# First layer, query-key-value layer and attention of a two-block network, put into one block of engine programs

## The chip, the core and the metric

The kernel runs on one core of a Trainium2 chip. The core has five engines that run their own instruction streams and meet through semaphores: TensorE (PE in the rows; PEld is its weight load) for matrix products, VectorE (DVE), ScalarE (ACT), GpSimd (POOL), and SyncE (SP), which here only issues DMA transfers. Matrix products go to eight PSUM banks of 512 columns; everything else that is on the chip lies in SBUF. The metric is the device time of one execution, in microseconds (us).

## What is computed

The input `x` has 16 sequences (batches) of 512 tokens with 128 features. Four layers follow each other, each as `x = x + layernorm(layer(layernorm(x)))`. Only the first two matter here; the first layer is a linear recurrence over the tokens, and the second begins with causal attention:

```python
# layer 1
u = jnp.einsum('bld,nd->bln', x, B)
_, h = jax.lax.associative_scan(combine, (aa, u), axis=1)   # h[t] = A * h[t-1] + u[t]
y = jnp.einsum('bln,on->blo', h, W) + b
# layer 2, first part: 16 heads of 8
h = _rms(x, n1_w)
q = _rms(heads(wq), qn_w)
k = _rms(heads(wk), kn_w)
v = heads(wv)
scores = jnp.einsum('bhqd,bhkd->bhqk', q, k) * HD ** (-0.5)
attn = jax.nn.softmax(jnp.where(causal, scores, -jnp.inf), axis=-1)
ao = jnp.einsum('bhqk,bhkd->bhqd', attn, v)  # then @ wo.T, masked, added to x
```

After it come four experts with a router, a spectral state-space layer and a SwiGLU layer.

## The kernel before

The kernel is a list of phases, `PHASES` (L2021): `first_layer`, `qkv_layer`, `attention_layer`, `expert_layer`, `spectral_and_swiglu_layers`. Each phase allocates its own SBUF tiles and semaphores, opens one `nc.Block()` and writes one program for each engine into it. At the end of a block all five engines meet at a barrier, and none begins the next block's program before the last has arrived. `X` (the running activations) and `XL` stay in SBUF for all batches; everything is done in tiles of 128 tokens, four tiles to a batch.

**`first_layer`** (L255) works in eight couples of two batches. For each couple DVE takes the statistics of `X` (`x_stats`), POOL turns them into scale and offset (`invert_x`), ACT normalises into `XL`, PE transposes and projects, DVE runs the recurrence (`scan`, L330), PE makes the output `y` in a bank (`output`, L454), DVE takes the statistics of `y` (`y_stats`, L297 on a bank), POOL inverts them (`invert_y`, L358), ACT normalises them into `XL` (`normalise_y`, L406), and POOL adds `XL` to `X` (`add`, L373). The order of these steps on each engine is written out in the loops at L339, L375, L417 and L458. POOL's last steps are `invert_y(7)`, `add(6)`, `add(7)`; DVE's last are `scan(7)` and `y_stats(7)`; PE's last is `output(7)`.

**`qkv_layer`** (L499) is a software pipeline over the 16 batches. `Pipeline.step(s)` (L89) runs on one engine, for each of its stages, the batch that is due in step `s`. For batch `b`: DVE takes statistics (`x_stats`, L150 to L565); POOL computes the two reciprocal roots (`invert`, L606) and writes the normalised activations to `XL` (`normalise`, L618 and L620, which sets `q_xl_ready`); DVE makes `h` (L574); PE transposes it (L672); ACT copies it (L634); PE projects to q, k and v (L679 to L683); DVE copies v with its column of ones into `v1` (`take_v`, L584, L585); the q and k vectors are normalised (PE L691, ACT L648 to L651, DVE L590, L591) and split into three bf16 parts (ACT `high` L656, DVE `leave` L598, ACT `mid` L660, POOL `low` L612). SP stores the parts and `v1` to DRAM (L534, L528) and loads the first two batches' heads for attention (`load_first`, L537). SP's last act is to wait for all stores (L548). DVE's program begins with four memsets (L553 to L557), three of which write the ones and zeros of `v1`.

**`attention_layer`** (L772) runs over batches; the list `order_of_work` (L719) sets the order on every engine. Before the scores of a batch come the maxima for its softmax: PE computes q times k with the mask (L899, L912), DVE reduces (L1028), POOL splits the maxima (L1080 to L1088), PE transposes them (L983), ACT copies them (L1015), SP writes them into rows of `Q` (`shift`, L841), and only then PE computes the scores (L892), ACT the exponentials into the tiles `E` (L1001), POOL zeroes the upper triangle (L1071) and PE multiplies by v (L953). Each batch has two halves of eight heads, each with one such `shift`. DVE's program begins with a memset of the bank for the products with v (L1021), and PE waits for it before anything else (L858). ACT begins with `round_weights` (L208) and POOL with `weight_remainders` (L220), which prepare expert weights.

## Time and profile before

| | us |
|---|---|
| median of 3 runs | 1469.67 (1469.58 to 1470.67) |
| time of the profiled execution | 1471.32 |
| span of the profiled execution | 1469.5 |
| busy in the span: PE | 1217.8 (83%) |
| busy in the span: DVE | 1137.7 (77%) |
| busy in the span: ACT | 930.4 (63%) |
| busy in the span: POOL | 632.7 (43%) |

The profile is of one execution. All start times in it count from the start of the span. The first layer takes 0 to 87 us of it, the query-key-value layer 87 to 240, attention 241 to about 770, and the experts and the last two layers the rest. In the rows, an entry in brackets is the time for which the engine was idle before, and the instruction whose end released it; "PEq L275" and "PEq L522" stand for PE's sequencer at the end of a block, that is, for the barrier. Names are the program's: `s_` tiles belong to the first layer, `q_` tiles to the query-key-value layer, `a_` tiles to attention.

### The profile page before, as it was taken

The page shows a single profiled execution, that of the slowest core. Times are in us where ns is not written, and L with a number is a line of the kernel's source. Part 1 is how long each engine was busy: PE and PEld are TensorE (multiplying, and loading weights), DVE is VectorE, ACT ScalarE, POOL GpSimd, SP SyncE. Part 2 cuts the span into 40 slices and gives each one's busy share as a digit, 9 for nine tenths or more (in the row PEclk, how much of TensorE's full clock was granted, in tenths as well). Part 3 has the DMA queues.
Part 4 walks back from the last instruction along what each step waited for, and adds up shares of the span by engine and source line. Part 5 has one row for each costly group of instructions (what it writes and reads, how often), then busy time and mean ns, then how long its engine had stood idle before and what let it go on. Part 6 is the DMA issues. An engine that isn't in the chain of part 4 may idle for free. (4 is left out here: it accounts for less than half of the span.)

```text
span 1469.5 us, 34652 instructions
## 1 busy us (share of the span) xinstructions
PE 1217.8 (83%) x10376; PEld 795.5 (54%) x10376; DVE 1137.7 (77%) x3626; ACT 930.4 (63%) x1847; POOL 632.7 (43%) x842
## 2 busy tenths in 40 slices
PE   5747773899999999999987999999999476157996
PEld 3433331444455545445436888888888222046885
DVE  7858766898898999879816788888887768895773
ACT  7837663587778778778774655555555573066663
POOL 5768763343344344434333132232232540076764
PEclk9969896799999999999997999999999686557999
DMA  8003553012222212212100000000000000000111
GB/s 219 2 18 129 207 185 109 21 63 67 65 74 69 65 60 69 73 60 69 42 2 1 1 1 1 1 0 0 0 1 1 1 1 1 0 1 1 35 30 51
DMA packets 49424, 66.02 MB, mean 45 GB/s; under 512 B 6451, under 2 KB 38966, under 8 KB 49334
## 3 DMA queue, kind: packets, MB, share of 16 engines
q1 hardware_dynamic: 49334, 64.94, 13.7%
q8 instruction: 42, 0.69, 0.2%
q14 instruction: 48, 0.39, 0.1%
HBM read 40.28 MB, written 23.86 MB: 44 GB/s over the span
## 5 line engine op out<-in xcount | busy, mean ns | idle before, releaser
L1028 DVE TENSOR_REDUCE a_neg<-bank 128x1 f32<-128x512 f32 (+3 forms) x768 | 409.5, 594 | 58.0 <-PE bank L912 47.7
L1001 ACT ACTIVATE a_E<-bank 128x512 f32<-128x512 f32 (+2 forms) x768 | 355.8, 531 | 108.5 <-PE bank L892 108.0
L1071 POOL TENSOR_SCALAR_AFFINE_SELECT a_E<-a_E 128x512 f32<-128x512 f32 x256 | 162.2, 634 | 264.8 <-ACT a_E L1001 255.4
L899 PE MATMUL bank<-K,Q 48*128 48x512 bf16 (+3 forms) x1024 | 166.3, 313 | 26.3 <-DVE bank L1021 17.2
L892 PE MATMUL bank<-Q,K 51*128 51x256 bf16 (+3 forms) x1024 | 171.4, 307 | 14.1 <-DMA Q<-a_shiftT 11.5
L953 PE MATMUL bank<-a_E,V 128*18 128x512 f32 (+3 forms) x2048 | 178.4, 442 | 1.8 <-issue 1.3
L912 PE MATMUL bank<-maskb,identb 64*128 64x128 bf16 x2048 | 147.6, 223 | 0.0
L912 PEld LDWEIGHTS bank<-maskb,identb 64*128 64x128 bf16 x2048 | 114.4, 99 | 36.9 <-issue 5.9
L1244 ACT ACTIVATE e_G<-bank 128x512 f32<-128x512 f32 x112 | 65.4, 599 | 74.0 <-PE bank L1199 74.0
L892 PEld LDWEIGHTS bank<-Q,K 51*128 51x128 bf16 x1024 | 53.9, 94 | 106.3 <-ACT a_E L1001 79.1
L899 PEld LDWEIGHTS bank<-K,Q 48*128 48x128 bf16 x1024 | 56.8, 95 | 91.5 <-DVE a_neg L1028 45.9
L1214 PEld LDWEIGHTS bank<-down,e_H 128*128 128x128 f32 x768 | 93.1, 191 | 3.9
L1279 POOL TENSOR_TENSOR X<-X,e_z 128x512 f32<-128x512 f32 (+1 forms) x16 | 24.6, 1538 | 163.8 <-DVE e_z L1397 163.8
L1214 PE MATMUL bank<-down,e_H 128*128 128x96 f32 x768 | 92.1, 273 | 0.0
L165 DVE TENSOR_TENSOR e_G_part<-e_G,e_G_part 128x512 fp32r<-128x512 f32 x80 | 68.8, 874 | 12.6 <-ACT e_G_part L1246 10.0
L1382 DVE SCALAR_TENSOR_TENSOR XL<-bank,e_wts,XL 128x96 f32<-128x96 f32 (+1 forms) x256 | 63.4, 309 | 10.1 <-PE bank L1214 5.8
L953 PEld LDWEIGHTS bank<-a_E,V 128*18 128x18 f32 x2048 | 41.2, 97 | 44.7 <-issue 17.4
L1269 POOL TENSOR_TENSOR e_pr<-e_euler,e_part 128x16 f32<-128x16 f32 x16 | 46.4, 2901 | 38.3 <-DVE e_part L1334 38.3
L1244 ACT ACTIVATE e_H<-bank 128x512 f32<-128x512 f32 x64 | 34.8, 596 | 37.2 <-PE bank L1199 37.2
L1518 ACT ACTIVATE s_A<-bank 128x512 f32<-128x512 f32 x48 | 28.6, 597 | 45.4 <-PE bank L1551 45.3
L1790 POOL TENSOR_TENSOR s_rstd<-s_ve,minus_half 128x8 f32<-128x8 f32 x8 | 13.4, 1679 | 97.9 <-DVE s_ve L1747 97.8
L691 PE MATMUL bank<-q_sq,const 128*128 128x512 f32 x64 | 38.7, 737 | 19.6 <-ACT q_sq L641 19.6
(292 smaller groups left out, 2770.2 us busy)
## 6 DMA issues: line engine op xcount, KB each, us to landing
qk_parts<-q_parts SPq DMA_DIRECT2D x16, 768.0 KB, 4.5
v_ones<-q_v SPq DMA_DIRECT2D x16, 432.0 KB, 5.4
V<-v_ones SPq DMA_DIRECT2D x16, 432.0 KB, 5.4
Q<-qk_parts SPq DMA_DIRECT2D x64, 96.0 KB
K<-qk_parts SPq DMA_DIRECT2D x64, 96.0 KB
X<-in_x SPq DMA_DIRECT2D x8, 512.0 KB, 7.1
Q<-qk_parts SPq DMA_DIRECT2D x64, 64.0 KB
K<-qk_parts SPq DMA_DIRECT2D x64, 64.0 KB
```

The lines of the kernel that those rows point to most:

```text
L165: return ops.tensor_tensor(dst, src, high.bitcast(F32), ALU.subtract)
L892: return nc.tensor.matmul(bank_of(("score", g, 2 * k + x, 0))[:, at:at + wide], K[rows, p, h // 2, kt * P:(kt + 1) * P], Q[rows, p, h // 2 ...
L899: return nc.tensor.matmul(bank_of(("max", g, 2 * k + x, 0))[:, at:at + wide], Q[rows, mp, h // 2, qt * P:(qt + 1) * P], K[rows, mp, h // 2 ...
L912: return nc.tensor.matmul(bank_of(("max", g, 2 * k + x, 0))[:, at:at + P], identb[rows, n, :], maskb[rows, n, :], start=False, stop=(n == 1))
L953: last = nc.tensor.matmul(pv_bank[32 * j:32 * j + 2 * (HD + 1), kt * P:T], value_columns(g, j, kt, p), E[g % 2][kt][:, j, :], start=(kt == ...
L1001: nc.scalar.activation(E[g % 2][kt][:, heads[0]:heads[-1] + 1:2, :], bank_of(("score", g, 2 * k + x, 0))[:, 0:len(heads) * wide].rearrange ...
L1028: nc.vector.tensor_reduce(out=neg[:, 1 - p, qt, x, pair:pair + nh], in_=bank_of(("max", g, 2 * k + x, 0))[:, 0:nh * wide].rearrange("p (h ...
L1071: nc.gpsimd.affine_select(out=E[g % 2][kt][:, :, 0:P], in_=E[g % 2][kt][:, :, 0:P], compare_op=ALU.is_ge, fill=0.0, base=0, pattern=[[0, G ...
L1214: last = nc.tensor.matmul(out_bank[n_out % 2][:, t * WIDE:(t + 1) * WIDE], hid[MOE_LAST[e]][:, k, t * P:(t + 1) * P], down[:, e, k, :], st ...
L1244: last = nc.scalar.activation(dst[:, c, :], up_banks[n % 2][c][:, :], ACT.Silu if name == "e1a" else ACT.Gelu)
L1269: nc.gpsimd.tensor_tensor(pr[:, :, :].rearrange("p t e -> p (t e)"), euler[:, :], part[:, :, :].rearrange("p t e -> p (t e)"), ALU.pow).th ...
L1382: last = nc.vector.scalar_tensor_tensor(acc, out_bank[n_out % 2][:, t * WIDE:(t + 1) * WIDE], wts[:, t, e:e + 1], acc, ALU.mult, ALU.add)
```

## The change

The three phases become one, `first_qkv_and_attention_layers`, with one block. Each layer's function now returns its five engine programs, and each engine runs them one behind the other. The two barriers between the layers are gone, and the waits that they stood for are written out as semaphores. Four things move with that:

- **Tiles.** All three layers' tiles are alive at once, so `lent_tiles` allocates one set, and the first layer's tiles and attention's `E`, `outT`, `ao` and `aoT` are laid over the query-key-value layer's tiles. The first layer's PSUM banks are renumbered, so that the next layer's first transposes don't fall on the last outputs.
- **First boundary, DVE and POOL.** DVE runs step 0 of its query-key-value pipeline (the statistics of batch 0) between `scan(7)` and `y_stats(7)`. POOL runs steps 0 and 1 (`invert(0)`, `normalise(0)`, `invert(1)`) between `add(6)` and `add(7)`.
- **Memsets.** The three memsets of `v1`, which now holds first-layer tiles, move from the start of DVE's program to `take_v` of batch 0.
- **Waits.** In place of the barriers: `x_stats(b)` waits for the `add` of its couple, PE's first projection for the last `normalise_y` (the banks), PE's attention for the last `qn_ready`, and ACT's attention, behind `round_weights`, for the last `low` and for all stores. SP's waits for the weights and the stores stay.

```diff
-def first_layer(nc, io, X, XL, const, ident, minus_half, bank, sb, sem, scratch, w, attn):
+def first_layer(nc, io, X, XL, const, ident, minus_half, bank, sb, sem, scratch, w, attn, lent, handed, qkv):
...
-    xT, h = sb("s1_xT", [P, 4, T]), sb("s1_h", [P, 4, T])
+    xT, h = (lent[x][:, :, :, :].rearrange("p a c t -> p (a c) t") for x in ("rest", "qn"))
...
-    xT_bank, u_bank, y_bank = bank[0:2], bank[2:4], bank[4:8]
+    xT_bank, u_bank, y_bank = bank[6:8], bank[4:6], bank[0:4]
+    handed.update(added=added, z_ready=z_ready, weights_in=weights_in, weights=16 * len(list(weight_loads(w, io))))
...
                 if step >= 2:
                     scan(step - 2)
+            if step == COUPLES + 1:
+                qkv["vector"](dve).step(0)
...
                 if 3 <= step < COUPLES + 3:
                     invert_y(step - 3)
+            if step == COUPLES + 3:
+                qkv["gpsimd"](pool).steps(0, 2)
                 if step >= 4:
                     add(step - 4)
...
-            nc.vector.memset(cols[:, 3:4], RMS_EPS)
-            columns = v1[:, :, :, :, :].rearrange("p a t n c -> p (a t n) c")
-            nc.vector.memset(columns[:, :, HD + 1:2 * (HD + 1)], 0.0)
-            nc.vector.memset(columns[:, :, HD:HD + 1], 1.0)
-            nc.vector.memset(columns[:, :, 3 * HD + 2:3 * HD + 3], 1.0).then_inc(filled, 1)
+        dve.wait_ge(handed["weights_in"], handed["weights"])
+        nc.vector.memset(cols[:, 3:4], RMS_EPS).then_inc(filled, 1)
...
                 b = 2 * i + p
+            dve.wait_ge(handed["added"], b // 2 + 1 if isinstance(b, int) else COUPLES)
...
                 dve.wait_ge(v_ready, 2 * i + p + 1)
+            if isinstance(i, int) and i == p == 0:
+                columns = v1[:, :, :, :, :].rearrange("p a t n c -> p (a t n) c")
+                nc.vector.memset(columns[:, :, HD + 1:2 * (HD + 1)], 0.0)
+                nc.vector.memset(columns[:, :, HD:HD + 1], 1.0)
+                nc.vector.memset(columns[:, :, 3 * HD + 2:3 * HD + 3], 1.0)
...
+            if isinstance(i, int) and i == p == 0:
+                pe.wait_ge(handed["weights_in"], handed["weights"])
+                pe.wait_ge(handed["z_ready"], COUPLES)
...
-    E = [[sb(f"a_E{gb}{kt}", [P, GROUP, T - P * kt]) for kt in range(NT)] for gb in range(2)]
+    places = [[("sq", 0), ("rest", 0), ("h", 0), ("rest", GROUP * (T - P))], [("qn", 0), ("parts", 0), ("hT", 0), ("parts", GROUP * (T - P))]]
+    E = [[part_of(*places[gb][kt], GROUP * (T - P * kt)).rearrange("p (j q) -> p j q", j=GROUP) for kt in range(NT)] for gb in range(2)]
...
             pe.wait_ge(prepared, 1)
+        pe.wait_ge(handed["qn_ready"], B)
...
             round_weights(nc, act, w, rounded)
+        act.wait_ge(handed["low_ready"], B)
+        for stored in handed["stored"]:
+            act.wait_ge(stored, B // 2 * 16)
...
+    with nc.Block() as block:
...
+        @block.vector
+        def _(dve):
+            first[1](dve)
+            begun["vector"](dve).rest(1)
+            attention[1](dve)
+
+        @block.gpsimd
+        def _(pool):
+            first[2](pool)
+            begun["gpsimd"](pool).rest(2)
+            attention[2](pool)
...
-PHASES = [first_layer, qkv_layer, attention_layer, expert_layer, spectral_and_swiglu_layers]
+PHASES = [first_qkv_and_attention_layers, expert_layer, spectral_and_swiglu_layers]
```

**POOL at the first boundary.** The next rows are POOL's from the last `invert_y` on, before the change; what stands in brackets is the semaphore that an instruction waits for.

```order
L358 TENSOR_TENSOR s_rstd<-s_ve,minus_half 128x8 [waits s1_var2]
L359 TENSOR_SCALAR s_minus_mean<-s_moments 128x8
L361 TENSOR_TENSOR s_offset<-s_minus_mean,s_rstd 128x8
L373 TENSOR_TENSOR X<-X,XL 128x1024 [waits s1_z_ready] x2
L275 UNCONDITIONAL_BRANCH
L602 UNCONDITIONAL_BRANCH [waits barrier_Pool_Activation_PE_DVE_SP_gather]
L606 TENSOR_TENSOR q_rstd<-q_ve,minus_half 128x8 [waits q_var]
L618 TENSOR_TENSOR XL<-X,q_moments 128x512 [waits q_rstd]
L620 TENSOR_TENSOR XL<-XL,q_rstd 128x512
L606 TENSOR_TENSOR q_rstd<-q_ve,minus_half 128x8 [waits q_var]
L618 TENSOR_TENSOR XL<-X,q_moments 128x512 [waits q_rstd]
```

And the same place of POOL after the change; the first layer's small tiles now bear the name of the tile under them, `q_v`.

```order
L358 TENSOR_TENSOR q_v<-q_v,minus_half 128x8 [waits s1_var2]
L359 TENSOR_SCALAR q_v<-q_v 128x8
L361 TENSOR_TENSOR q_v<-q_v 128x8
L373 TENSOR_TENSOR X<-X,XL 128x1024 [waits s1_z_ready]
L607 TENSOR_TENSOR q_rstd<-q_ve,minus_half 128x8 [waits q_var]
L619 TENSOR_TENSOR XL<-X,q_moments 128x512 [waits q_rstd]
L621 TENSOR_TENSOR XL<-XL,q_rstd 128x512
L607 TENSOR_TENSOR q_rstd<-q_ve,minus_half 128x8 [waits q_var]
L373 TENSOR_TENSOR X<-X,XL 128x1024 [waits s1_z_ready]
L619 TENSOR_TENSOR XL<-X,q_moments 128x512 [waits q_rstd]
L621 TENSOR_TENSOR XL<-XL,q_rstd 128x512
```

The last `add` has moved behind two `invert` and one `normalise` of the next layer, and the barrier between them is gone.

**DVE at the first boundary.** DVE's rows from `scan(7)` on, before the change:

```order
L330 SCALAR_TENSOR_TENSOR s_h<-s_A,bank 128x512 [waits s1_y_ready,s1_u_ready] x2
L297 BN_STATS s_stats<-bank 128x6 [waits s1_y_ready]
L297 BN_STATS s_stats<-bank 128x6 x7
L300 BN_AGGR s_moments<-s_stats 128x2 x8
L302 TENSOR_SCALAR s_ve<-s_moments 128x8
L275 UNCONDITIONAL_BRANCH
L551 UNCONDITIONAL_BRANCH [waits barrier_Pool_Activation_PE_DVE_SP_release]
L553 MEMSET qkv_cols 128x1
L555 MEMSET q_v 128x64x9
```

After the change, with the same start:

```order
L329 SCALAR_TENSOR_TENSOR q_qn<-s_A,bank 128x512 [waits s1_y_ready,s1_u_ready] x2
L553 MEMSET qkv_cols 128x1 [waits s1_weights_in]
L150 BN_STATS q_stats<-X 128x6 [waits q_xl_ready,s1_added]
L150 BN_STATS q_stats<-X 128x6 x3
L153 BN_AGGR q_moments<-q_stats 128x2 x4
L560 TENSOR_SCALAR q_ve<-q_moments 128x4
L562 TENSOR_SCALAR q_ve<-q_moments 128x4
L296 BN_STATS q_v<-bank 128x6 [waits s1_y_ready]
L296 BN_STATS q_v<-bank 128x6 x7
L299 BN_AGGR q_v<-q_v 128x2 x8
L301 TENSOR_SCALAR q_v<-q_v 128x8
L150 BN_STATS q_stats<-X 128x6 [waits q_xl_ready,s1_added]
```

The statistics of batch 0 now stand ahead of those of the last couple's output, and the statistics of batch 1 right behind them.

**DVE at the second boundary.** DVE's last rows of the query-key-value layer and first of attention, before the change:

```order
L591 SCALAR_TENSOR_TENSOR q_qn<-bank,qkv_cols,q_sq 128x512
L598 TENSOR_TENSOR q_rest<-q_qn,q_parts 128x1024 [waits q_low_ready,q_high_ready]
L522 UNCONDITIONAL_BRANCH
L1019 UNCONDITIONAL_BRANCH [waits barrier_Pool_Activation_PE_DVE_SP_release]
L1021 MEMSET bank 128x512
L1028 TENSOR_REDUCE a_neg<-bank 128x1 [waits a_max_ready,a_nparts]
```

After the change:

```order
L593 SCALAR_TENSOR_TENSOR q_qn<-bank,qkv_cols,q_sq 128x512
L600 TENSOR_TENSOR q_rest<-q_qn,q_parts 128x1024 [waits q_low_ready,q_high_ready]
L1032 MEMSET bank 128x512
L1039 TENSOR_REDUCE a_neg<-bank 128x1 [waits a_max_ready,a_nparts]
```

The memset that PE waits for follows DVE's last `leave` with nothing between. PE's first attention product waits for it, for the heads of batch 0 and for the last `qn_ready`.

## Rows read from the trace of the kernel before

**Rows 1.** Busy time by window: window, length, PE, PEld, DVE, ACT, POOL busy; clock; DMA; GB/s

```profile
230.00:240.00 10.00, 0.00 (x0) 0.00 (x0) 1.93 (x1) 2.06 (x2) 4.01 (x2) 0.50 0.46 157
```

**Rows 2.** Timeline at the first boundary: start, length, engine, line, operation [idle before <- releaser]

```profile
74.85 1.93 PE L454 MATMUL bank<-s_WT,s_h 128*128 128x128 f32 x8
76.83 1.68 DVE L297 BATCH_NORM_STATS2 s_stats<-bank 128x6 f32<-128x128 f32 x8 [4.26 <-PE bank L454]
...
81.74 2.34 POOL L373 TENSOR_TENSOR X<-X,XL 128x1024 f32<-128x1024 f32 x1
...
84.79 2.34 POOL L373 TENSOR_TENSOR X<-X,XL 128x1024 f32<-128x1024 f32 x1 [0.71 <-ACT XL L406]
...
87.50 0.06 DVE L553 MEMSET qkv_cols<- 128x1 f32 x1 [8.04 <-PEq L275]
87.66 0.54 DVE L555 MEMSET q_v<- 128x576 f32 x1
...
88.28 0.23 DVE L150 BATCH_NORM_STATS2 q_stats<-X 128x6 f32<-128x128 f32 x1
...
89.94 1.70 POOL L606 TENSOR_TENSOR q_rstd<-q_ve,minus_half 128x8 f32<-128x8 f32 x1 [2.81 <-DVE q_ve L565]
...
91.76 2.57 DVE L574 TENSOR_SCALAR q_h<-X,q_moments,q_rstd 128x128 f32<-128x128 f32 x4 [0.17 <-POOL q_rstd L606]
...
94.38 1.12 PE L672 MATMUL bank<-const,q_h 128*128 128x128 f32 x4 [17.60 <-DVE q_h L574]
```

**Rows 3.** The same view, first two batches of the query-key-value layer

```profile
96.84 1.04 POOL L620 TENSOR_TENSOR XL<-XL,q_rstd 128x512 f32<-128x512 f32 x1
...
101.85 0.43 DVE L584 COPY q_v<-bank 128x256 f32<-128x256 f32 x1 [3.12 <-PE bank L683]
...
104.23 1.64 POOL L606 TENSOR_TENSOR q_rstd<-q_ve,minus_half 128x8 f32<-128x8 f32 x1 [2.45 <-DVE q_ve L565]
104.32 1.12 DVE L574 TENSOR_SCALAR q_h<-X,q_moments,q_rstd 128x128 f32<-128x128 f32 x4 [0.16 <-issue]
...
106.73 0.60 PE L672 MATMUL bank<-const,q_h 128*128 128x128 f32 x4
```

**Rows 4.** Timeline at the second boundary: last instructions of one layer, first of the next

```profile
231.04 1.93 DVE L598 TENSOR_TENSOR q_rest<-q_qn,q_parts 128x1024 f32<-128x1024 f32 x1 [1.12 <-ACT q_parts L656]
...
233.00 1.06 ACT L660 ACTIVATE q_parts<-q_rest 128x1024 bf16<-128x1024 f32 x1 [1.99 <-DVE q_rest L598]
234.13 2.12 POOL L612 TENSOR_TENSOR q_parts<-q_rest,q_parts 128x1024 bf16<-128x1024 f32 x1 [2.25 <-ACT q_parts L660]
240.62 0.48 DVE L1021 MEMSET bank<- 128x512 f32 x1 [7.65 <-PEq L522]
...
241.16 0.61 PE L899 MATMUL bank<-K,Q 48*128 48x512 bf16 x2 [17.19 <-DVE bank L1021]
```

**Rows 5.** Busy time by half microsecond: the last transfer of the query-key-value layer ends

```profile
239.50:240.00 0.50, 0.00 (x0) 0.00 (x0) 0.00 (x0) 0.00 (x0) 0.00 (x0) 0.50 0.06 16
```

**Rows 6.** Timeline, attention's first batch: first work of POOL and ACT that is waited for

```profile
256.08 0.21 POOL L1080 CAST a_nb<-a_neg 128x32 bf16<-128x32 f32 x1 [4.26 <-DVE a_neg L1028]
...
262.93 0.59 ACT L1015 ACTIVATE a_shiftT<-bank 24x512 bf16<-24x512 f32 x1 [17.48 <-PE bank L983]
```

**Rows 7.** Busy time by window: granted clock (third number from the end) at two changes

```profile
102.00:104.00 2.00, 2.00 (x8) 1.17 (x7) 1.85 (x12) 0.69 (x1) 0.00 (x0) 0.91 0.26 107
...
340.00:350.00 10.00, 8.34 (x102) 4.22 (x100) 6.04 (x12) 5.66 (x14) 3.78 (x10) 0.83 0.37 100
```

**Rows 8.** Timeline of the DMA queue: transfers that open each half batch of attention

```profile
291.78 1.59 SPq L841 DMA_DIRECT2D Q<-a_shiftT  x2
...
337.56 1.60 SPq L841 DMA_DIRECT2D Q<-a_shiftT  x2
...
355.24 1.59 SPq L841 DMA_DIRECT2D Q<-a_shiftT  x2
...
715.47 1.60 SPq L841 DMA_DIRECT2D Q<-a_shiftT  x2
```

1132 lines of the change are left out of this document (579 added, 553 removed).

## The prediction, made before the changed kernel ran

> **What bounds the kernel now.** I read the busy times by window first, to find where no engine works. Most of the span has PE or DVE near full; the window from 230 to 240 us is the emptiest of the first 320: PE 0.00, DVE 1.93, ACT 2.06 and POOL 4.01 us busy in 10, while the DMA engines work at 0.46 [rows 1]. Next I read the timeline at both ends of the query-key-value layer, and there the idle time in brackets: PE waits 17.60 us for its first transpose [rows 2] and 17.19 us for its first attention product [rows 4], and DVE 8.04 and 7.65 us for the barriers. No engine is the bound at these two places. What ends last is a chain through all of them, with a barrier across it. So the question is what each barrier holds back that could run, and how long the chain is without it. Durations are those of the profiled execution, and the sum is made against its time, 1471.32 us; that is 1.65 above the median of 1469.67, which I take as a spread that both kernels have. The bound for "same" is 0.2%, 2.9 us, about what this kernel's measurement can tell from no change.
>
> **First boundary.** Before, the chain is: POOL `add(6)` (to 84.08), `add(7)` (84.79 to 87.13), barrier, DVE's memset at 87.50 and first statistics at 88.28, POOL's root of batch 0 at 89.94 for 1.70 us, DVE's `h` of batch 0 at 91.76 for 2.57, PE's transpose at 94.38 [rows 2]. After, DVE's statistics of batch 0 stand between `scan(7)` and `y_stats(7)`. The latter sat idle 4.26 us before 76.83, until PE's last output ended [rows 2]. The moved work is 89.94 - 88.28 = 1.66 us at most, plus the 0.06 memset, and is covered; if it weren't, it would delay `y_stats(7)` and everything behind by its own 1.7. It needs only `add(0)`, long done. POOL then takes `add(6)` to 84.08 and the root of batch 0 at once, to 84.08 + 0.04 + 1.70 = 85.82. DVE is free (it ended its first-layer work before 81.74, when the last output's roots were made), has the statistics of batch 1 behind it, and starts `h` at about 85.94 instead of 91.76. Gain: 5.8 us.
>
> Does all that follows move by 5.8? PE's transpose does, to 88.6, and its projection waits for `normalise_y(7)`, whose end before was what released `add(7)` at 84.79 less a fraction [rows 2]: free. POOL has the `add(7)` of 2.34 us still to do, now between `invert(1)` and `normalise(1)`. From 85.82 on it does `normalise(0)` (before: within 89.94 + 1.70 = 91.64 to about 93.95, so 2.3), `invert(1)` (1.65), `add(7)` (2.34), `normalise(1)` (2.3), and ends that at 94.4. Before, `normalise(1)` ended at 96.84 + 1.04 = 97.88 [rows 3], so POOL alone moves by 3.5. Who waits for that? DVE's statistics of batch 3, by `q_xl_ready`. They come behind DVE's `take_v` of batch 0 at 101.85, which moves with PE to 96.1 [rows 3], so POOL is 1.7 us early, and DVE leads again. POOL's root of batch 3 had waited 2.45 us for DVE [rows 3]; that idle time is what takes up the `add`. The three memsets now stand in `take_v(0)`: 0.54 us for the large one [rows 2], 0.8 at most for all, since DVE had spent 88.28 - 87.50 = 0.78 on all four. They push `h` of batch 2 from 104.32 + 1.12 = 105.44 to 106.2 in the old times, and PE takes it at 106.73 [rows 3]: covered with 0.5 to spare, and worth up to 0.8 if that cover is gone. The added waits of `x_stats` on `s1_added` are on a semaphore that has long arrived. The trace has no row for such a wait; between nothing and 0.1 us each for 16 batches that is at most 1.6 on DVE, which in this layer is not the bound, and I take 0. Value for this boundary 5.8, bounds 3.5 (POOL leads) and 6.
>
> **Second boundary.** Before, DVE ends its last `leave` at 231.04 + 1.93 = 232.97; ACT ends `mid` at 234.06, POOL `low` at 236.25 [rows 4], and the last store is under way until about 239.8 [rows 5]. SP waits for that store, and so does the barrier, and so DVE's memset at 240.62 and PE's first product at 241.16 [rows 4]. After, the memset follows the `leave`: 233.02 instead of 240.62, gain 7.6. PE has been idle since before 230 [rows 1], its heads of batch 0 were loaded many batches ago, and the last `qn_ready` came ahead of `leave`. So PE starts at 233.6.
>
> What is late next? ACT must now wait for the last store by itself, and behind that wait are queued `copy_shift` and all exponentials. But `round_weights` stands ahead of it, and the first `copy_shift` came at 262.93 after 17.48 us idle [rows 6]. It moves to 262.93 - 7.6 = 255.3 in the old times, and the store is done at 239.8: 15 us of cover. POOL's `weight_remainders` start 7.1 us earlier with ACT (234.06 against 241.15, where ACT was the barrier's next), 0.5 less than DVE moves. POOL's first work that is waited for, at 256.08, had 4.26 us idle before it [rows 6], so 0.5 is covered. SP's stores wait ahead of its `shift` and is as well covered as ACT's. DVE's first maxima now run beside POOL's `low`; DVE's `leave` took 1.93 us where it overlapped POOL. Two us of such overlap at that rate, against nothing, is at most 0.7; DVE's maxima read PSUM, and I take 0. Value 7.6, bounds 6.9 and 7.7.
>
> **Tiles and banks.** The new places of `E`, `outT` and the rest change no instruction's shape. No row shows the price of an address. I take 0. From both sides I bound it by what runs of one kernel differ by, 1.1 us.
>
> **Sum.** 5.8 + 7.6 = 13.4. 1471.32 - 13.4 = 1457.9 for a profiled execution, and 1469.67 - 13.4 = 1456.3 us as median.
>
> **TensorE's clock.** It was at half (1.2 GHz) from before the first boundary until about 102.2, after PE had been busy again since 94.38, and then full (2.4 GHz): the window from 102 shows 0.91 [rows 7]. After the change PE is still idle from 74.85 + 1.93 = 76.8 to 88.6 at the first boundary, and from before 230 to 233.6 at the second, so I expect half clock at both starts as before, and no gain. But single falls in the middle of full load cost something: the window from 340 shows 0.83 [rows 7], and the half batch of attention around it took 355.24 - 337.56 = 17.68 us, where the three before 337.56 took 15.26 each [rows 8]. From 291.78 to 715.47 there are 27 half batches, 15.69 us each in the mean [rows 8], so all excess over 15.26 is 11.6 us. With 2.4 us for one that is some five falls.
>
> The Trainium skill, page "TensorE: Matmul & The Clock Gate", section on the HAM clock gate, says that the window over which activity is judged is free-running and does not restart with the kernel. By that rule a kernel moved by 13.4 us does not take its clock changes with it: falls can go or come at other batches. If they all moved along, the time is 1456.3; by the rule it is that with one, two or three falls more or fewer. No row of this trace tells these apart.
>
> **Rivals.**
> - *Falls of the clock change in number.* Two more or two fewer at 2.4 us: 1461.1 or 1451.5. For it: some five in 27 half batches show one, though all do the same work. Against a large effect: the three runs lie within 1.1 us.
> - *POOL leads at the first boundary*, its gain only 3.5: 1458.6. For it: `add(7)` now stands in the middle of POOL's work. Against: the 2.45 us idle [rows 3].
> - *The second boundary's gain isn't there, because something in attention's start still waits for the last store*: 1469.67 - 5.8 = 1463.9. The change would then not do what it says at the place where it is worth most. Against it: PE's first row waits for nothing of SP's.
> - *Slower.* Attention's half batches become long ones. At the start of each, PE waits for the `shift` transfer; where that wait and a fall of the clock meet, a half batch costs 2.4 more. It outweighs the gain from 13.4 / 2.4 = 6 further long half batches on, and is slower by 2.9 from 7; with 10 more it gives 1456.3 + 24 = 1480.3. Against it: the queue's transfers and their order in the loop are the same, and only some five were long before.
>
> **Chances.** Forecast 0.60, clock 0.22 (either side), POOL 0.08, store 0.05, slower 0.03, and 0.02 that what is won at the two boundaries is lost again before the end of attention, within 2.9 us of before. The range takes in the clock and POOL cases and the bounds. Its low end has two falls fewer and the 1.1 of the tiles: 1456.3 - 4.8 - 1.1 = 1450.4. Its high end has both boundaries at their lower bounds, 3.5 + 6.9 = 10.4, the 1.1 and the 1.6 of the added waits: 1469.67 - 10.4 + 1.1 + 1.6 = 1462.0, which holds two falls more as well. Faster by over 0.2%: 0.60 + 0.22 + 0.08 + 0.05 = 0.95, of which I move 0.01 to slower for the unpriced addresses: 0.94. Same 0.02, slower 0.04.
>
> **What would show it.** Right: DVE's `h` of batch 0 starts near 85.9 and PE's transpose near 88.6; `q_rest` of the last batch ends near 227.2, the memset follows it within 0.1, and PE's first attention product comes near 227.8; the first half batch of attention's loop starts 13.4 earlier than 291.78; the layers after attention are only moved. Wrong: POOL's `normalise(1)` is followed by a DVE that had waited for it; ACT or SP shows an idle time that a DMA transfer ends in front of the first `copy_shift`; the number of half batches of more than 17 us differs from before.

## The result, and the profile after

| | before | after |
|---|---|---|
| median, us | 1469.68 (1469.58 to 1470.67, 4 runs) | 1458.42 (1456.48 to 1461.59, 4 runs) |
| profiled execution, us | 1471.32 | 1457.32 |
| its span, us | 1469.5 | 1455.6 |
| TensorE's mean granted clock | .905 | .911 |

The ratio is 0.9911, with an interval of 0.9886 to 0.9936: 13.1 us less, between 9.4 and 16.8. The ratio and its interval are the measurement's own estimate; the two medians by themselves are 11.3 us apart, and the spans of the two profiled executions 13.9. The prediction was 13.4 less, and 1456.3 us as median.

The timeline of the changed kernel at the first boundary (start, length, engine, line, operation, in brackets the idle time before it and who ended it) answers to [rows 2, 3]. The first layer's small tiles bear the name of the tile they lie over.

```profile
74.20 0.29 DVE L150 BATCH_NORM_STATS2 q_stats<-X 128x6 f32<-128x128 f32 x1
...
74.92 2.35 POOL L373 TENSOR_TENSOR X<-X,XL 128x1024 f32<-128x1024 f32 x1 [1.01 <-ACT XL L407]
...
75.60 1.70 DVE L560 TENSOR_SCALAR q_ve<-q_moments 128x4 f32<-128x4 f32 x1
...
76.61 1.16 PE L454 MATMUL bank<-q_v,q_qn 128*128 128x128 f32 x8
77.81 1.68 DVE L296 BATCH_NORM_STATS2 q_v<-bank 128x6 f32<-128x128 f32 x8 [0.45 <-PE bank L454]
...
81.79 0.17 DVE L560 TENSOR_SCALAR q_ve<-q_moments 128x4 f32<-128x4 f32 x1
...
82.72 2.35 POOL L373 TENSOR_TENSOR X<-X,XL 128x1024 f32<-128x1024 f32 x1
...
85.02 1.67 POOL L607 TENSOR_TENSOR q_rstd<-q_ve,minus_half 128x8 f32<-128x8 f32 x1
...
86.73 2.66 DVE L571 TENSOR_SCALAR q_h<-X,q_moments,q_rstd 128x128 f32<-128x128 f32 x4 [4.70 <-POOL q_rstd L607]
...
89.44 1.12 PE L672 MATMUL bank<-const,q_h 128*128 128x128 f32 x4 [11.67 <-DVE q_h L571]
...
90.61 2.34 POOL L373 TENSOR_TENSOR X<-X,XL 128x1024 f32<-128x1024 f32 x1
...
94.09 1.09 POOL L621 TENSOR_TENSOR XL<-XL,q_rstd 128x512 f32<-128x512 f32 x1
...
96.29 0.54 DVE L580 MEMSET q_v<- 128x576 f32 x1 [0.77 <-PE bank L686]
...
97.59 0.86 DVE L150 BATCH_NORM_STATS2 q_stats<-X 128x6 f32<-128x128 f32 x4
...
99.29 1.64 POOL L607 TENSOR_TENSOR q_rstd<-q_ve,minus_half 128x8 f32<-128x8 f32 x1 [0.19 <-DVE q_ve L562]
```

The statistics of batch 0 start at 74.20, before the last output is there; `add(6)` ends at 85.07, the root follows at once, and PE's transpose is at 89.44. From the end of `add(6)` to the transpose it is 4.37 us now, where it was 10.30 [rows 2]. PE's idle time there fell from 17.60 to 11.67. The last row is POOL's root of batch 3: the 2.45 us that POOL waited for DVE [rows 3] are 0.19, so the late `add(7)` has nearly filled them, and DVE still leads. The row at 94.09 is the end of POOL's `normalise(1)`; it is done at 95.18, 2.4 us before DVE takes the statistics of batch 3 at 97.59, which need it.

The moved statistics took longer than they had in their old place. DVE was busy with them from 74.20 to 77.37, 3.17 us, because one instruction of 0.17 us (81.79) took 1.70 (75.60). It ran beside POOL's `add(5)` and ended with it, at 77.30 and 77.27. The last couple's statistics had 0.45 us of idle time left before them, and still waited only for PE.

At the second boundary, where [rows 4, 6] were read:

```profile
225.85 1.93 DVE L600 TENSOR_TENSOR q_rest<-q_qn,q_parts 128x1024 f32<-128x1024 f32 x1 [1.12 <-ACT q_parts L657]
...
226.72 4.76 SPq L534 DMA_DIRECT2D qk_parts<-q_parts  x2
...
227.88 0.48 DVE L1032 MEMSET bank<- 128x512 f32 x1
228.42 0.61 PE L909 MATMUL bank<-K,Q 48*128 48x512 bf16 x2 [9.65 <-DVE bank L1032]
...
228.94 2.13 POOL L613 TENSOR_TENSOR q_parts<-q_rest,q_parts 128x1024 bf16<-128x1024 f32 x1 [2.25 <-ACT q_parts L661]
...
243.35 0.21 POOL L1090 CAST a_nb<-a_neg 128x32 bf16<-128x32 f32 x1 [3.92 <-DVE a_neg L1039]
...
250.36 0.59 ACT L1027 ACTIVATE a_shiftT<-bank 24x512 bf16<-24x512 f32 x1 [17.31 <-PE bank L993]
```

The memset follows the last `leave` with 0.10 between, where 7.65 lay before [rows 4]. The stores and POOL's `low` now run beside attention. ACT's first `copy_shift` came after 17.31 us idle that PE's products ended, not a transfer; POOL's first work had 3.92 left of its 4.26 [rows 6]. No row shows an instruction that waited for the last store.

The whole span in milestones of the two profiled executions, in us (the first `scan(7)` is the last couple's scan; a shift is the transfer that opens a half batch of attention, [rows 8]):

| stretch | before | after | difference |
|---|---|---|---|
| start to `scan(7)` | 70.23 | 71.94 | +1.71 |
| to the first transpose | 24.15 | 17.50 | -6.65 |
| to the last `leave` | 136.66 | 136.41 | -0.25 |
| from there to the memset | 9.58 | 2.03 | -7.55 |
| to the first shift | 22.92 | 23.16 | +0.24 |
| to the first half batch of the loop | 28.24 | 29.55 | +1.31 |
| its 27 half batches | 423.69 | 420.98 | -2.71 |
| from there to the end of the span | 754.0 | 754.0 | 0 |

Each milestone is the start of what it names. The two boundaries give 14.2 us less; the other rows add up to 0.3 more. The three largest of them, +1.71, +1.31 and -2.71, lie where the granted clock differs. The first goes with the number of falls ahead of it: in the fourteen traces of this document `scan(7)` starts at 70.2 to 71.0 us in the eight with one fall, at 71.4 to 72.0 in the five with two, and at 72.7 in the one with three. Windows of the changed kernel (window, length, busy time of PE, PEld, DVE, ACT, POOL, granted clock, DMA share, GB/s):

```profile
50.00:60.00 10.00, 8.48 (x39) 6.01 (x38) 8.96 (x51) 8.20 (x23) 8.35 (x8) 0.83 0.00 1
60.00:70.00 10.00, 8.28 (x44) 5.97 (x43) 6.13 (x28) 7.96 (x22) 6.70 (x8) 0.89 0.00 1
...
249.20:253.20 4.00, 2.55 (x20) 1.11 (x20) 3.19 (x7) 0.59 (x1) 0.00 (x0) 0.50 0.01 3
...
330.00:340.00 10.00, 8.45 (x97) 3.76 (x100) 6.16 (x12) 5.79 (x14) 3.79 (x10) 0.83 0.26 81
...
690.00:700.00 10.00, 8.12 (x91) 3.17 (x86) 5.40 (x11) 4.44 (x11) 3.15 (x9) 0.83 0.20 70
```

The first two hold two stretches at half clock (1.2 GHz) in the first layer, within 50 to 55 and 67 to 72, where the kernel before had one, within 58 to 62. The last two hold the only falls in attention's loop; before had three, at 344, 378 and 624. And before had one rise in attention's first batch, 21 us behind the memset, where the changed kernel, in the third window above, stayed at half:

```profile
262.00:266.00 4.00, 2.12 (x22) 0.92 (x20) 3.46 (x8) 0.59 (x1) 0.00 (x0) 0.90 0.02 6
```

The shifts of the changed kernel, at the places of [rows 8]:

```profile
280.59 1.59 SPq L851 DMA_DIRECT2D Q<-a_shiftT  x2
...
325.83 1.60 SPq L851 DMA_DIRECT2D Q<-a_shiftT  x2
...
343.67 1.59 SPq L851 DMA_DIRECT2D Q<-a_shiftT  x2
...
682.10 1.60 SPq L851 DMA_DIRECT2D Q<-a_shiftT  x2
...
701.57 1.60 SPq L851 DMA_DIRECT2D Q<-a_shiftT  x2
```

The half batch with the fall at 334 took 17.84 us, the last one of the loop, with the fall at 692, 19.47. In the traces without a fall there the last takes 17.4 to 17.5, and 17.9 in one, early2's.

### The profile page after: what moved, and what is told of

The parts are those of the page before. It is cut to its first block and busy times, and to the rows that moved or that the text cites. A ratio compares the mean times of both kernels' runs of the same rounds, so it can differ in the third digit from the quotient of the medians.

```text
span 1455.6 us, 34644 instructions
## 1 busy us (share of the span) xinstructions
PE 1215.6 (84%) x10376; PEld 793.8 (55%) x10376; DVE 1141.7 (78%) x3626; ACT 930.9 (64%) x1847; POOL 631.9 (43%) x842
## 3 DMA queue, kind: packets, MB, share of 16 engines
q1 hardware_dynamic: 49334, 64.94, 13.9%
## 5 line engine op out<-in xcount | busy, mean ns | idle before, releaser
L902 PE MATMUL bank<-Q,K 51*128 51x256 bf16 (+3 forms) x1024 | 171.0, 306 | 14.4 <-DMA Q<-a_shiftT 11.9
L1013 ACT ACTIVATE q_rest<-bank 128x384 f32<-128x384 f32 (+1 forms) x192 | 73.7, 458 | 26.8 <-PE bank L902 26.7
L1013 ACT ACTIVATE q_sq<-bank 128x512 f32<-128x512 f32 x128 | 69.5, 594 | 30.9 <-PE bank L902 30.8
L1013 ACT ACTIVATE q_qn<-bank 128x512 f32<-128x512 f32 x128 | 69.5, 594 | 28.6 <-PE bank L902 28.6
L1013 ACT ACTIVATE q_parts<-bank 128x384 f32<-128x384 f32 (+1 forms) x192 | 74.9, 474 | 5.9 <-PE bank L902 5.9
L1081 POOL TENSOR_SCALAR_AFFINE_SELECT q_hT<-q_hT 128x512 f32<-128x512 f32 x32 | 20.3, 634 | 83.2 <-ACT q_hT L1013 83.2
L1859 POOL TENSOR_TENSOR s_rstd<-s_ve,minus_half 128x8 f32<-128x8 f32 x8 | 13.4, 1679 | 98.2 <-DVE s_ve L1816 98.1
```

The source lines that it names most:

```text
L902: return nc.tensor.matmul(bank_of(("score", g, 2 * k + x, 0))[:, at:at + wide], K[rows, p, h // 2, kt * P:(kt + 1) * P], Q[rows, p, h // 2 ...
L1013: nc.scalar.activation(E[g % 2][kt][:, heads[0]:heads[-1] + 1:2, :], bank_of(("score", g, 2 * k + x, 0))[:, 0:len(heads) * wide].rearrange ...
```

## The experiments

Each was measured beside the kernel before on the same chip. Medians of the kernel before differ by chip and by series, 1468.5 to 1478.5, so kernels are compared by differences within one series. As above, the ratios in the tables are estimates of their own, and differ from the quotient of two medians by up to 0.0014. The theory of the prediction is that each boundary gives what its chain holds back, about 6 and 7.5 us, and that falls of the clock move freely; the rivals are those of the prediction, and one formed from the first result: that the spread after (5 us in 4 runs, against 1.1) is a property of the changed kernel.

### The changed kernel again, and each boundary held back

`again` is the changed kernel unaltered. In `hold_second` DVE waits where the second barrier stood, and ACT's first work of attention too:

```diff
+        dve.wait_ge(handed["low_ready"], B)
+        for stored in handed["stored"]:
+            dve.wait_ge(stored, B // 2 * 16)
         nc.vector.memset(pv_bank[:, :], 0.0).then_inc(prepared, 1)
...
-        round_weights(nc, act, w, rounded)
         act.wait_ge(handed["low_ready"], B)
         for stored in handed["stored"]:
             act.wait_ge(stored, B // 2 * 16)
+        round_weights(nc, act, w, rounded)
```

In `hold_first` the first boundary is as before, with a semaphore in the barrier's place:

```diff
-            if step == COUPLES + 1:
-                qkv["vector"](dve).step(0)
...
+        dve.wait_ge(added, COUPLES)
+        qkv["vector"](dve).step(0)
...
-            if step == COUPLES + 3:
-                qkv["gpsimd"](pool).steps(0, 2)
             if step >= 4:
                 add(step - 4)
...
+        qkv["gpsimd"](pool).steps(0, 2)
```

with `v1`'s memsets back at the start of the layer, and ACT waiting for the last `add`. `add_ahead` is the last part alone: POOL's `steps(0, 2)` behind `add(7)`, DVE's as in the changed kernel. That one prices where `add(7)` stands.

> The changed kernel once more, unaltered, to see how far its runs spread and where. Theory A (the gain is 6.0 us at the first boundary and 7.5 at the second, and the rest of a run's time is where TensorE's clock falls): in the trace the first attention product comes 7.5 to 7.6 us after the place it would have from the first boundary, as in the first profile of the changed kernel (DVE's last leave 225.85 + 1.93, memset 227.88), and the median is 1457 to 1460; half batches of attention over 16.5 us stand at other batches than in the first profile. Rival (the spread is of the chip, not of the clock): the long half batches stand at the same batches, and the kernel before spreads as far in the same rounds, over 3 us.

> The changed kernel with the second boundary closed again: DVE's memset and ACT's round_weights wait for the last low and for all stores, as the barrier made them; the first boundary stays open. Theory A: DVE's memset comes 7.5 us later against its last leave, and the kernel is 7.5 us slower than the changed one, about 1466, so 4 to 6 faster than before. Rival (attention's start was paced by something else, and the early start is given back inside attention): it takes the time of the changed kernel, within 2.

> The changed kernel with the first boundary closed again: DVE's step 0, POOL's steps 0 and 1 and ACT's table load come after all eight adds, and the memsets of v1 stand at the start again. Theory A: h of batch 0 begins 5.8 to 6.0 us later against add(6) than in the changed kernel, and the kernel takes 1458.4 + 6 = about 1464. Rival (the query-key-value layer is paced by its stores, and takes up an early start): it takes the time of the changed kernel within 2, and the two boundaries together give no more than the second alone.

> The changed kernel with POOL's add(7) ahead of the next layer's steps 0 and 1 instead of behind them. Theory A (POOL is the engine that leads at the first boundary): POOL takes its root of batch 0 at the end of add(7), 3.1 us later against add(6) (0.7 of waiting and 2.34 for the add), and the kernel is about 3 us slower than the changed one, 1461.5. Rival (some other wait, on the bank or on ACT, leads there): no difference, 1458.4 within 1.

| | median, us (runs) | ratio to before (interval) |
|---|---|---|
| before | 1468.50 (1462.97 to 1475.88, 20) | |
| again | 1453.89 (1450.08 to 1458.15, 6) | 0.9898 (0.9871 to 0.9925) |
| hold_second | 1462.07 (1456.02 to 1468.62, 11) | 0.9952 (0.9931 to 0.9973) |
| hold_first | 1459.93 (1455.95 to 1463.13, 9) | 0.9938 (0.9916 to 0.9960) |
| add_ahead | 1457.60 (1455.59 to 1460.34, 6) | 0.9922 (0.9898 to 0.9946) |

(A twelfth run of hold_second took 2886.56 us and is left out; with it the median is 1462.24.)

All four were expected about 4 us higher than they came out, since the expectations added to the first median, 1458.4; `again` took 1453.89 where 1457 to 1460 was expected. The differences between them are what the theory speaks of.

Timeline of hold_second:

```profile
223.81 1.93 DVE L600 TENSOR_TENSOR q_rest<-q_qn,q_parts 128x1024 f32<-128x1024 f32 x1 [1.12 <-ACT q_parts L657]
...
233.06 0.48 DVE L1035 MEMSET bank<- 128x512 f32 x1 [7.33 <-DMA qk_parts<-q_parts]
233.60 0.61 PE L909 MATMUL bank<-K,Q 48*128 48x512 bf16 x2 [16.87 <-DVE bank L1035]
```

From the last `leave` to the memset it is 9.25 us, in the changed kernel 2.03: the second boundary is worth 7.2 in the trace, and 8.2 between the medians. The row names what ends the wait: the last store, `qk_parts<-q_parts`. The barrier only passed it on; against 9.58 with a barrier, the barrier itself cost 0.3.

Timeline of hold_first, and then of add_ahead:

```profile
85.23 2.34 POOL L373 TENSOR_TENSOR X<-X,XL 128x1024 f32<-128x1024 f32 x1 [0.71 <-ACT XL L406]
87.63 0.06 DVE L552 MEMSET qkv_cols<- 128x1 f32 x1 [7.73 <-POOL X L373]
...
94.49 1.11 PE L671 MATMUL bank<-const,q_h 128*128 128x128 f32 x4 [17.26 <-DVE q_h L574]
```

```profile
86.41 2.34 POOL L373 TENSOR_TENSOR X<-X,XL 128x1024 f32<-128x1024 f32 x1 [0.71 <-ACT XL L406]
88.71 1.67 POOL L606 TENSOR_TENSOR q_rstd<-q_ve,minus_half 128x8 f32<-128x8 f32 x1
90.41 2.66 DVE L570 TENSOR_SCALAR q_h<-X,q_moments,q_rstd 128x128 f32<-128x128 f32 x4 [7.75 <-POOL q_rstd L606]
```

From `scan(7)` to the first transpose: 23.05 in hold_first, 21.15 in add_ahead, 17.50 in the changed kernel. So of the first boundary's 5.6 us, moving `add(7)` back gives 3.65, and having DVE's statistics early 1.9. The medians say 3.7 for `add_ahead` and 6.0 for `hold_first`. The rival by which POOL leads with a gain of 3.5 is out: in `add_ahead` POOL has done the same work by the end of `normalise(1)` as in the changed kernel, but for 0.71 us of waiting ahead of `add(7)`, so if POOL led from there, the two would lie within a microsecond. The spread is no property of the changed kernel: before spread by 12.9 us in 20 runs, and `again` by 8.

The loop of `again`, in the windows where the changed kernel had its first fall:

```profile
330.00:340.00 10.00, 9.33 (x145) 4.81 (x141) 8.41 (x16) 7.49 (x17) 4.09 (x11) 1.00 0.33 98
```

No fall, and none in the whole of attention's loop, with instructions that are the same to the last one. Attention from first to last shift took 458.93, against 465.17 in the first trace. That is 6.2 us between two executions of one kernel. The two half batches with falls account for 4.6 of them (17.84 - 15.3 and 19.47 - 17.4), the one ahead of the loop for 0.6 (29.55 - 28.97); the rest wasn't followed up. The prediction quotes from the Trainium skill (page "TensorE: Matmul & The Clock Gate", section on the HAM clock gate) that the window over which activity is judged is free-running. That falls come and go between two executions of one kernel fits this.

### Filling PE's wait, and going further at both boundaries

What makes the clock fall in a full loop? One theory was that a fall needs PE's wait for the shift at the start of a batch, so that filling it would end the falls. `filler` puts four products, whose result the next one overwrites, ahead of that wait. They need the bank, so the wait for the bank moves ahead too:

```diff
+                n_heads = len(SCORE_PAIRS[k][1])
+                wait_for_bank(("score", g, 2 * k, 0), *around)
+                if k == 0 and g == 0:
+                    for n in range(FILLERS):
+                        nc.tensor.matmul(bank_of(("score", 0, 0, 0))[:, 0:T], K[0:ROWS, p, 0, 0:P], Q[0:ROWS, p, 0, 0:T], start=True, stop=True)
                 if k == 0 and g % 2 == 0:
                     pe.wait_ge(shift_in[g // 2], counted(32 * (b + 1)))
-                n_heads = len(SCORE_PAIRS[k][1])
-                wait_for_bank(("score", g, 2 * k, 0), *around)
```

`early2` carries the idea of the change further at the first boundary: PE waited 11.67 us there, and POOL's roots of batch 0 don't need the last couple at all.

```diff
+            if step == COUPLES + 2:
+                qkv["gpsimd"](pool).step(0)
             if 3 <= step < COUPLES + 3:
                 invert_y(step - 3)
...
-            if step == COUPLES + 3:
-                qkv["gpsimd"](pool).steps(0, 2)
-            if step >= 4:
+            if 4 <= step < COUPLES + 2:
                 add(step - 4)
...
+        qkv["gpsimd"](pool).steps(1, 4)
+        add(COUPLES - 2)
+        qkv["gpsimd"](pool).step(4)
+        add(COUPLES - 1)
```

ACT's table load moves ahead of `normalise_y(7)` with it. `early2_mem` does the same at the second boundary, the memset of the bank before the last `leave` and not behind it:

```diff
-        nc.vector.memset(pv_bank[:, :], 0.0).then_inc(prepared, 1)
...
-            begun["vector"](dve).rest(1)
+            qkv_dve = begun["vector"](dve)
+            qkv_dve.depth -= 2
+            qkv_dve.rest(1)
+            dve.drain()
+            nc.vector.memset(common["bank"][7][:, :], 0.0).then_inc(handed["prepared"], 1)
+            qkv_dve.steps(B + 4, B + 5)
             attention[1](dve)
```

and `early2_mem_fill` has the four products too.

> The changed kernel, with four extra products of 512 columns into the bank of the first scores of each batch, ahead of PE's wait for the shift transfer; their result is overwritten. They fill the wait of up to 1.7 us at which PE stands idle once in a batch. Theory C (the long half batches of attention come from falls of TensorE's clock that follow this idle time): no fall of the clock between the second and the last batch, no half batch over 16.5 us but the last, and attention's loop takes 458 to 459 us from the first shift to the last, as in the best trace so far, where the first profile of the changed kernel took 465.2; the time is then 2 to 4 us under the changed kernel's median of all its runs, 1455.7. Rival (the falls don't hang on this idle time): falls and long half batches as before, and the time is up by what the four products cost where the wait was shorter than they are, 16 x 0.3 = 5 us.

> The changed kernel with POOL's work at the first boundary in another order: the root of batch 0 ahead of invert_y(7), normalise and roots of batches 0 to 3 right behind it, and add(6) and add(7) behind those and behind the roots of batch 4; ACT's table load ahead of normalise_y(7). Theory A (POOL leads there, and behind it ACT's last normalise_y): the first projection begins 15.3 us after scan(7) instead of 19.5, and the kernel is 4.2 us faster than the changed one. Rival (the adds that are put off push the query-key-value pipeline later on, or its stores pace it): 0 to 1 us faster.

> early2, and DVE's memset of the bank for the products with v moved ahead of the last leave, so that PE can begin attention's first products while DVE still does that. Theory A (the chain at the second boundary is leave, memset, first product, first maximum): DVE's first maximum comes right behind the last leave instead of 1.5 us later, and the kernel is 1.4 us faster than early2, within what the runs can tell. Rival (something later in the start of attention leads, POOL's remainders or ACT): no change in the time from the last leave to the first shift, 25.2 us.

> early2_mem with the four extra products of filler. Theory A and C together: about 1455.7 - 4.2 - 1.4 - 3 = 1447. If the rival to C holds, about 1455.

| | median, us (runs) | ratio to before (interval) |
|---|---|---|
| before | 1478.53 (1471.21 to 1481.88, 11) | |
| filler | 1464.15 (1462.78 to 1469.85, 6) | 0.9917 (0.9892 to 0.9942) |
| early2 | 1456.45 (1447.54 to 1461.66, 7) | 0.9864 (0.9841 to 0.9887) |
| early2_mem | 1455.39 (1453.36 to 1457.68, 6) | 0.9853 (0.9829 to 0.9876) |
| early2_mem_fill | 1456.90 (1453.85 to 1460.94, 6) | 0.9859 (0.9834 to 0.9884) |

The group of PE's first products of a half batch, in the changed kernel and then in filler (the last number is its idle time that the shift's transfer ended):

```profile
L902 PE MATMUL bank<-Q,K 51*128 51x256 bf16 (+3 forms) x1024 | 171.0, 306 | 14.4 <-DMA Q<-a_shiftT 11.9
```

```profile
L903 PE MATMUL bank<-Q,K 51*128 51x256 bf16 (+3 forms) x1024 | 174.9, 306 | 9.4 <-DMA Q<-a_shiftT 4.6
```

The wait was filled, 11.9 to 4.6 us, and the kernel got no faster: attention took 469.5 us, with one fall, at 691; `early2_mem_fill`, with falls at 422 and 692, took 471.28 where `early2_mem`, with one at 608, took 464.48. That does not refute the theory, for the products did not fill every wait. What stands ahead of each fall is in the traces, here of the changed kernel's at 334 and of filler's at 691:

```profile
333.03 0.44 PE L902 MATMUL bank<-Q,K 51*128 51x384 bf16 x2 [1.55 <-DMA Q<-a_shiftT]
```

```profile
692.72 0.60 PE L933 MATMUL bank<-Q,K 48*128 48x512 bf16 x1 [3.20 <-issue]
```

In fourteen traces attention's loop has 17 falls. Fourteen begin at the end of a wait of 1.19 to 1.89 us for the shift, or within 2 us behind it. The other three stand at the loop's last half batch, where PE is idle for 1.3 us in most traces, without a releaser in the profile, and was for 1.85, 2.93 and 3.20 in these; early2's 1.85 had no fall. No fall of the loop comes without such an idle time. But of 70 waits for the shift of 1 us or more, 56 had no fall behind them, one of 1.78 us among them. In filler two such waits were left (five in the changed kernel) and no fall stood behind either; of the four left in `early2_mem_fill` one, of 1.26 us, had the fall at 422. So a wait or another idle time of PE came before every fall that was seen, and what decides which of them bring one stays open. A kernel without any of these waits was not run.

The products themselves cost more than they saved: filler's 26 half batches ahead of the last took 403.07 us, against 397.96 in `again`, neither with a fall; the rest of the 10.6 us between the two attentions is 1.5 ahead of the loop and 4.0 in the last half batch, with its idle 3.20 and its fall.

Timeline of early2:

```profile
75.71 1.67 POOL L613 TENSOR_TENSOR q_rstd<-q_ve,minus_half 128x8 f32<-128x8 f32 x1 [0.18 <-DVE q_ve L568]
...
83.17 1.12 PE L677 MATMUL bank<-const,q_h 128*128 128x128 f32 x4 [6.36 <-DVE q_h L577]
85.34 2.07 PE L687 MATMUL bank<-q_hT,Wq 128*128 128x512 f32 x2 [1.05 <-ACT q_hT L640]
```

and of early2_mem:

```profile
222.68 0.48 DVE L1149 MEMSET bank<- 128x512 f32 x1 [0.24 <-issue]
223.22 0.61 PE L915 MATMUL bank<-K,Q 48*128 48x512 bf16 x2 [6.73 <-DVE bank L1149]
223.56 1.93 DVE L606 TENSOR_TENSOR q_rest<-q_qn,q_parts 128x1024 f32<-128x1024 f32 x1 [0.40 <-ACT q_parts L662]
225.42 5.14 DVE L1043 TENSOR_REDUCE a_neg<-bank 128x1 f32<-128x512 f32 x10
```

In early2 `scan(7)` to the first transpose is 12.92 us instead of 17.50, so 4.6 won (4.4 to the first projection, where 4.2 was expected). In early2_mem PE's first attention product starts before the last `leave` does, but DVE owes both the `leave` and the maxima, so from `leave` to the first shift the gain is only 1.6 of the 2.9 by which the memset moved (23.54 against 25.18).

### Both boundaries held, and the version that is best

`hold_both` is `hold_first` and `hold_second` together: the changed kernel's one block, tiles and banks, without either gain. `again2` is the changed kernel, `both_early` is `early2_mem` once more, `before_again` the kernel before, unaltered.

> The changed kernel with both boundaries closed again, by the edits of hold_first and hold_second together: what is left of the change is that tiles lie over other tiles, that banks are renumbered and that the waits are semaphores. Theory A (the tiles' places cost nothing, and a barrier costs no more than what it holds back, 0.3 us each): the time of the kernel before on the same chip, less 0 to 2 us, ratio 0.9985 to 1.0. Rival (the new places of E and the scores' banks slow attention or speed it up): the ratio to the kernel before is off by more than 0.3%, and attention's loop in the trace, from the first shift to the last, is longer or shorter than the 458 to 467 us of the others.

> The changed kernel on the chip of hold_both and of the kernel before, for the direct comparison. Theory A: 13.5 us faster than the kernel before, ratio 0.9908, and 12 to 13.5 faster than hold_both. Rival (part of the gain was the chip's): less than 10 us between this and hold_both.

> early2_mem once more, beside the changed kernel on the same chip. Theory A: 4.2 + 1.6 = 5.8 us faster than again2, ratio to the kernel before 0.987. Rival (the earlier comparison across chips was chance): within 2 us of again2.

> The kernel before once more, unaltered, for a second trace of it. Theory C (a fall of TensorE's clock in attention is decided by where the load lies against a window that the kernel doesn't set, so it moves from run to run): the half batches of more than 17 us between 300 and 700 us are not those that begin at 337.56, 370.33 and 617.59 in the first trace, while the two boundaries cost the same: 24.2 us from scan(7) to the first transpose, less up to 1.1, and 9.6 from the last leave to the memset. Rival (the falls belong to the kernel's own pattern of load): the same half batches are long again.

| | median, us (runs) | ratio to before (interval) |
|---|---|---|
| before | 1472.92 (1467.91 to 1479.64, 17) | |
| hold_both | 1471.27 (1466.25 to 1480.24, 12) | 0.9997 (0.9976 to 1.0019) |
| again2 | 1461.39 (1455.49 to 1463.48, 6) | 0.9916 (0.9888 to 0.9945) |
| both_early | 1455.03 (1448.67 to 1458.30, 6) | 0.9884 (0.9857 to 0.9910) |
| before, measured beside before_again | 1477.42 (1472.13 to 1480.20, 9) | |
| before_again | 1473.99 (1468.93 to 1480.09, 8) | 0.9985 (0.9960 to 1.0010) |

With both boundaries held nothing is left of the gain: tiles over others, other banks and the added waits in 16 batches cost and give nothing that can be measured. Between `hold_both` and `again2` it is 9.9 us by the medians, below the 12 expected and just under the 10 that the rival named (that part of the gain was the chip's). Their profiled executions are 8.1 apart and show where: the two boundaries give 13.2 (23.89 to 17.91, and 9.25 to 2.03), but attention took 467.91 in again2 and 464.33 in hold_both, 3.6 more, and the start up to `scan(7)` 1.3 more. Against the kernel before, the changed kernel's ratio is 0.9898 to 0.9916 in three series, so the gain is not one chip's. The falls of again2:

```profile
330.00:340.00 10.00, 8.48 (x100) 3.72 (x94) 6.68 (x13) 6.05 (x13) 3.81 (x10) 0.83 0.33 102
...
610.00:620.00 10.00, 8.22 (x96) 3.61 (x96) 6.38 (x13) 5.84 (x13) 3.81 (x10) 0.83 0.28 93
```

The first fall is where the changed kernel's was, the second is not. `before_again` had falls at 375 and 471, where before had 344, 378 and 624; two of its half batches, not counting the loop's last, took over 17 us:

```profile
368.21 1.59 SPq L841 DMA_DIRECT2D Q<-a_shiftT  x2
385.78 1.58 SPq L841 DMA_DIRECT2D Q<-a_shiftT  x2
...
462.26 1.59 SPq L841 DMA_DIRECT2D Q<-a_shiftT  x2
480.35 1.58 SPq L841 DMA_DIRECT2D Q<-a_shiftT  x2
```

They took 17.57 and 18.09. Neither the theory nor the rival of this run came out whole: the half batch at 368.21 is the one that was long before, at 370.33, the one at 462.26 was not, and two that were long were not again. The boundaries cost what they had, 23.37 us from `scan(7)` to the first transpose and 9.59 from the last `leave` to the memset. `both_early` is 6.4 us faster than the changed kernel on the same chip (5.8 expected), all its runs below five of again2's six, and 17 to 18 faster than before: it beats both.

## Why the prediction was right, and where it was not

**Size and sign.** 13.4 was predicted, 13.1 measured (9.4 to 16.8); the median of 1458.42 lies 2.1 above the forecast, inside the range and inside the spread that one kernel has. That the two differences agree to 0.3 is in part luck: the same pair of kernels is 14.6 and 11.5 us apart by the medians in two later series, and in the first pair of traces three effects of the clock cancel.

**First boundary.** Predicted 5.8, by the end of `add(6)`. From there to the transpose the traces show 5.93 less, and hold_first, by the medians, 6.0. The difference of 6.65 from `scan(7)` on has 0.7 that is not the change's: the last output's products ran at half clock before (1.93, [rows 2]), and took 1.16 after, at full. In `before_again`, where they ran at full too, that stretch is 23.37, so 5.9 more than 17.50. The stated times of `h` (85.9) and of the transpose (88.6) were missed by 0.8, since `add(6)` itself ended 1.0 later in this execution, at 85.07; the distances held within 0.2. One term of this boundary was mis-sized without effect on the sum: the moved statistics were to take 1.66 us at most, and took 3.17, beside POOL's `add(5)`. Of the 4.26 us that were to cover them 0.45 was left in this trace. That `add(7)` in the middle of POOL's work would be taken up by its 2.45 us idle is shown by the 0.19 that is left. The same step, that POOL's 3.5 would not lead, is shown by add_ahead too.

**Second boundary.** Predicted 7.6, read 7.55, and 7.2 in hold_second's trace; the 0.3 between is the barrier itself. (The first boundary's cost as much: 23.37 us in `before_again` against 23.05 in `hold_first`, from `scan(7)` to the transpose.) The covers that were named (15 us for ACT, 4.26 for POOL) held: 17.31 and 3.92 us of idle time remain.

**Tiles, banks, added waits.** Taken as 0 with 1.1 and 1.6 as bounds; hold_both at 0.9997 (0.9976 to 1.0019) bears out 0, to within 3.5 us.

**The clock: the step that was mis-sized.** The prediction counted "some five falls" from 11.6 us of excess at 2.4 each. The trace had three. The excess holds other things: the last half batch takes 17.4 us or more in the traces without a fall there too, 2.1 that are no fall, and the half batch at 617 took 19.1, so 3.8 with one fall, whose stretch at half clock was twice as long as the others' (624 to 632). Nor are the 2.4 all the fall's. Half batches with a wait for the shift of 1.7 to 1.8 us and no fall took 16.4 to 16.6, and with a fall of under 4 us behind such a wait 18.1 (`before_again` at 462, `again2` at 606), so the fall adds some 1.6 and the wait more than 1. A look at the clock of each window would have given the count; dividing by one fall's price did not.

The same part expected "half clock at both starts as before, and no gain": true of the starts, but before had a rise to 0.90 at 262 in the first batch that after lacked, and that batch took 28.24 and 29.55 us. The rise alone does not explain that: hold_both had none and took 28.43, and again2 had one and took 29.72. What the stretch from the memset to the loop goes with, in these traces, is how long after the memset the half clock ends for good. It is 50.6 us where that was 31 us (`hold_second`), 51.2 to 51.6 where it was 35 to 36.5 (`before`, `before_again`, `hold_both`, `hold_first`, `add_ahead`, `early2`), and 52.1 to 52.9 where it was 37.5 to 39.5 (the changed kernel, `again` and `again2`). No run sets this apart from other causes.

So the loop's first half batch came 11.2 us earlier and not 13.4 as the last part of the prediction had it, and the 27 after it, with one fall fewer, gave 2.7 back. The rival by which falls change in number was thus there, and with the others of its kind it cancelled in this pair by luck: +1.7, +1.3 and -2.7. So did the stretch from the first transpose to the last `leave`, -0.25 in this pair: it lies between 134.65 (`before_again`) and 137.20 (`again`) in traces of these two kernels.

**"A spread that both kernels have"** was right, but 1.1 us was far too small a figure for it. Runs of the kernel before lie 12.9 us apart on one chip, and its medians on three chips 10, nearly the width of the whole range; two series on one chip gave 1472.92 and 1477.42.

## What to carry to other kernels

Price a barrier by what it holds back: follow the chain across it in the timeline, from the last thing that the next layer truly needs, and look whether the engine that gets late work had idle time that takes it up. A barrier's own 0.3 us was little beside the 6 and 7.5 that it held. Look too at what runs beside the work that you move, since it can take longer there: 3.17 us and not 1.66 here. Then ask the same of each step left on the chain, since two more moves (roots ahead of the last couple, memset ahead of the last `leave`) gave another 6.4. Judge gains of a few microseconds by milestones within the trace beside the medians, because falls of the clock move whole stretches by as much.

## What was not expected of the hardware

- A fall of the granted clock to half that lasted under 4 us stood in half batches of 16.7 to 18.2 us, where 15.3 is usual, one of just under 7 us in half batches of 19.1 and 19.4; part of that is the wait ahead of the fall. (The loop's last half batch is not counted here.) Falls come to 0 to 3 per trace in the 420 us of attention's loop, and differ for the same instructions: attention took 458.93, 465.17 and 467.91 us in three traces of the changed kernel.
- Each of the 17 falls in the loop stands within 2 us of the end of a wait of PE of 1.19 to 1.89 us, or at an idle time of 1.85 to 3.20 us at the loop's end. Most such waits have no fall behind them.
- Falls were near the same place, 375 to 383, in three traces of kernels with the old timing (before, before_again, hold_both), near 334 to 340 in two of the three of the changed kernel, and the others elsewhere. Whether something in the loop favours these places was not tried.
- Four added products in PE's wait took 7.3 us of waiting away in 16 batches and made attention no faster; 26 half batches without a fall took 5.1 us longer with them.
- A DVE instruction on 128x4 elements took 0.17 us in other places, and 1.70 and 2.02 where it ran beside a POOL `add` of 128x1024, ending within 0.03 us of it both times (75.60 and 90.95 in the changed kernel).
- No cost is seen at the end of a block of programs or at a jump to the next beyond the barrier's 0.3 us: with semaphores in place of the barriers (`hold_both`) the time was the same within the interval.
